# Weight casts spread over the whole attention, seven weight tiles loaded for block 0, and a ninth weight tile that holds the next expert's last quarter

## The diff under test

All 160 casts (128 of W1, 32 of W2's quarter 0) are spread evenly over slots 30 on of attention; before, 128 + 12 were in attention, 12 behind its last loads and 8 in block 1. Small buffers of gating move into the pool, which grows to seven tiles, and seven of block 0's tiles are loaded during the last pair of heads, where it was six. All blocks read W2's quarter 0 as bf16. The buffer of w_o goes: w_o is loaded into the first W1 buffer after the last block's use of it. In its place stands a ninth tile, `ahead`, beside the buffer of W2's quarter 3. In the first block of an expert it is loaded with quarter 3 of the next expert, and in each of blocks 1 to 16 VectorE copies 8192 columns into the quarter's buffer, from an address that a register gives: from `ahead` where the expert is new, else from the buffer itself. GpSimd waits for that copy before it goes on to the loads of the next block.

```diff
...
-ROUTE_STEPS = 13
+ROUTE_STEPS = 15
 NXA = 16
 NXO = 8
+NAH = 16
 NQ1 = 4
 NCAST = 4 * NQ1 * NE
-NC2A, NC2B = 12, 20
-NC2L = 8
-CAST_FROM = 60
+NCAST2 = 32
+CAST_FROM = 30
...
-        s0, s1 = u0 + CAST_FROM, u0 + per * (NPAIR - 1) - 30
-        at = [(s0 + k * (s1 - s0) // NCAST, 1, k) for k in range(NCAST)]
-        s0 = u0 + per * 4
-        at += [(s0 + k * (s1 - s0) // NC2A, 2, k) for k in range(NC2A)]
-        for ci, (s, layer, k) in enumerate(sorted(at)):
-            self.slots[s].items.append(("cast", ci, layer, k))
+        s0, s1 = u0 + CAST_FROM, u0 + per * (NPAIR - 1) - 12
+        for ci in range(NCAST + NCAST2):
+            layer, k = (1, ci) if ci < NCAST else (2, ci - NCAST)
+            self.slots[s0 + ci * (s1 - s0) // (NCAST + NCAST2)].items.append(("cast", ci, layer, k))
...
+    ws32 = [E(nc.sbuf_tensor(f"mws32{h}", [128, NB], I32)) for h in range(2)]
+    new32 = E(nc.sbuf_tensor("mnew32", [128, NB], I32))
...
-    pool = E(nc.sbuf_tensor("pool", [128, 53504], BF16))
+    pool = E(nc.sbuf_tensor("pool", [128, 7 * 8192], BF16))
...
+    rmsb = carve(2 * D).bitcast(F32)
+    Lg, Ld, eg, t128 = [carve(256).bitcast(F32) for i in range(4)]
+    pt2 = carve(512).bitcast(F32)
+    ohb, ghi, glo = carve(128), carve(8 * NE), carve(8 * NE)
     W1S = [pool[:, q * 8192:(q + 1) * 8192] for q in range(4)]
-    W2S = [pool[:, (4 + q) * 8192:(5 + q) * 8192] for q in range(2)]
-    YSV = [pool[:, 49152 + i * 2 * D:49152 + (i + 1) * 2 * D].bitcast(F32) for i in range(2)]
+    W2S = [pool[:, (4 + q) * 8192:(5 + q) * 8192] for q in range(3)]
...
-                    w.wait_ge(s_cast[i], 16 * ((NCAST + NC2A) // 4))
+                    w.wait_ge(s_cast[i], 16 * ((NCAST + NCAST2) // 4))
...
+                last_cast = g_.to_reg(NE * 256 - 1)
+                for q in range(3):
                     for h in range(2):
-                        g_.indirect_dma_start(W2S[q][:, h * 4096:(h + 1) * 4096], None, w2q[:, :],
+                        g_.indirect_dma_start(W2S[q][:, h * 4096:(h + 1) * 4096], None, (w2q if q else w2qb)[:, :],
                                               IndirectOffsetOnAxis(wh32[h][:, q * NB:q * NB + 1], 0),
-                                              bounds_check=last_half, oob_is_err=False).then_inc(s_gw2[q][h], 16)
-                for k in range(NC2B - NC2L):
-                    cast(NCAST + NC2A + k, 2, NC2A + k)
...
+                    step(v.tensor_scalar(same[:], skip[:], 65536.0, None, ALU.mult))
+                    step(v.tensor_scalar(skip[:], skip[:], -8192.0, 8192.0, ALU.mult, ALU.add))
+                    step(v.tensor_copy(new32[:], skip[:]))
+                    step(v.scalar_tensor_tensor(skip[:], ebl[:], 128.0, same[:], ALU.mult, ALU.add))
...
+                    step(v.tensor_scalar(nb_[:], nb_[:], -1.0, float(NB), ALU.mult, ALU.is_ge))
+                    step(v.scalar_tensor_tensor(same[:], nb_[:], 65536.0, same[:], ALU.mult, ALU.add))
+                    step(v.tensor_scalar(nx[:], nx[:], -1.0, None, ALU.add))
+                    step(v.scalar_tensor_tensor(same[:], nx[:], 128.0, same[:], ALU.mult, ALU.add))
+                    step(v.tensor_scalar(same[:], same[:], rtf[:, RTF_P + 3:RTF_P + 4], None, ALU.add))
+                    for h in range(2):
+                        step(v.tensor_scalar(same[:], same[:], 1.0 if h else 2.0, None, ALU.add if h else ALU.mult))
+                        step(v.tensor_copy(ws32[h][:], same[:]))
...
-        w2s = W2S + [Em(nc.sbuf_tensor(f"mw2{i}", [128, 8 * 1024], BF16))[:] for i in range(2, 4)]
-        wob = Em(nc.sbuf_tensor("mwo", [128, 8 * D], BF16))
+        two = Em(nc.sbuf_tensor("mw23", [128, 2 * 8192], BF16))
+        w2s = W2S + [two[:, 0:8192]]
+        ahead = two[:, 8192:16384]
+        wob = w1s[0]
...
-        ysv = YSV
-
-        XO = [w1s[i // 4].bitcast(F32)[:, (i % 4) * D:(i % 4 + 1) * D] for i in range(NXO)]
+        ysv = [Em(nc.sbuf_tensor(f"mysv{i}", [128, D], F32))[:] for i in range(2)]
+
+        XO = [(w1s[1], ahead)[i // 4].bitcast(F32)[:, (i % 4) * D:(i % 4 + 1) * D] for i in range(NXO)]
...
-                            if tc % 4 == 0:
-                                sy.wait_ge(s_h, 32 * b + 8 * (tc // 4 + 1))
+                            if tc == 0:
+                                sy.wait_ge(s_h, 32 * b + 16)
+                            if tc == 4:
+                                sy.wait_ge(s_w2cp, NAH)
...
                 for b in range(NB):
-                    if b == NB - 3:
-                        g_.dma_start(wob[:], w_o_in).then_inc(s_wol, 16)
                     if b >= 2:
                         g_.wait_ge(s_silu, 32 * (b - 1))
                     g_.indirect_dma_start(b1blk[b % 2][:], None, b1r[:, :],
                                           IndirectOffsetOnAxis(b1i32[:, b:b + 1], 0)).then_inc(s_gb1[b % 2], 16)
-                    for n_, (kind, q) in enumerate(((1, 0), (1, 1), (2, 0), (1, 2), (2, 1), (1, 3), (2, 2), (2, 3))):
-                        if b == 1:
-                            k = NC2A + NC2B - NC2L + n_
-                            g_.wait_ge(s_cast[(NCAST + k) % 4], 16 * ((NCAST + k) // 4))
-                            g_.dma_start(w2qb[k // 2 * 128:k // 2 * 128 + 128, k % 2 * 2048:k % 2 * 2048 + 2048],
-                                         w2q[k // 2 * 128:k // 2 * 128 + 128, k % 2 * 2048:k % 2 * 2048 + 2048]
-                                         ).then_inc(s_cast[(NCAST + k) % 4], 16)
-                        if b == 0 and (kind == 1 or q < 2):
+                    for kind, q in ((1, 0), (1, 1), (2, 0), (1, 2), (2, 1), (1, 3), (2, 2), (2, 3)):
+                        if (b == 0 and (kind == 1 or q < 3)) or (1 <= b <= NAH and (kind, q) == (2, 3)):
                             continue
                         at = IndirectOffsetOnAxis(wi32[:, q * NB + b:q * NB + b + 1], 0)
                         if kind == 1:
@@ -1045,17 +1064,23 @@
                             g_.indirect_dma_start(w1s[q], None, w1qb[:, :], at, bounds_check=last_row,
                                                   oob_is_err=False).then_inc(s_gw1[q], 16)
                         else:
-                            if b == 2 and q == 0:
-                                for i in range(4):
-                                    g_.wait_ge(s_cast[i], 16 * ((NCAST + NC2A + NC2B) // 4))
                             for h in range(2):
                                 if b >= 1:
                                     g_.wait_ge(s_w2d, 8 * (b - 1) + 2 * q + h + 1)
                                 at = IndirectOffsetOnAxis(wh32[h][:, q * NB + b:q * NB + b + 1], 0)
                                 g_.indirect_dma_start(w2s[q][:, h * 4096:(h + 1) * 4096], None,
-                                                      (w2qb if b >= 2 and q == 0 else w2q)[:, :], at,
-                                                      bounds_check=last_cast if b >= 2 and q == 0 else last_half,
+                                                      (w2q if q else w2qb)[:, :], at,
+                                                      bounds_check=last_half if q else last_cast,
                                                       oob_is_err=False).then_inc(s_gw2[q][h], 16)
+                    if b < NAH:
+                        if b >= 1:
+                            g_.wait_ge(s_w2cp, b)
+                        for h in range(2):
+                            g_.indirect_dma_start(ahead[:, h * 4096:(h + 1) * 4096], None, w2q[:, :],
+                                                  IndirectOffsetOnAxis(ws32[h][:, b:b + 1], 0),
+                                                  bounds_check=last_half, oob_is_err=False).then_inc(s_ah[h], 16)
+                g_.wait_ge(s_h, 32 * (NB - 1) + 8)
+                g_.dma_start(wob, w_o_in).then_inc(s_wol, 16)
...
                     for ffc in range(8):
-                        if ffc % 4 == 0:
+                        if ffc % 4 == 0 and q == 3 and 1 <= b <= NAH:
+                            t.wait_ge(s_w2cp, b)
+                        elif ffc % 4 == 0 and q == 3:
+                            t.wait_ge(s_gw2[q][ffc // 4], 16 * (max(b - NAH, 0) + 1))
+                        elif ffc % 4 == 0:
                             t.wait_ge(s_gw2[q][ffc // 4], 16 * (b + 1))
...
+                at_ = v.alloc_register("tile_from")
...
+                    if 1 <= b <= NAH:
+                        v.reg_load(at_, new32[0:1, b:b + 1])
+                        new = v.snap(at_, min_val=0, max_val=8192)
+                        v.wait_ge(s_w2d, 8 * b)
+                        for h in range(2):
+                            v.wait_ge(s_ah[h], 16 * b)
+                        v.tensor_copy(w2s[3], two[:, ds(new, 8192)]).then_inc(s_w2cp, 1)
...
```

More of the change, by code:

```diff
@@ L4 @@
 import concourse.mybir as mybir
-from concourse.bass import IndirectOffsetOnAxis
+from concourse.bass import IndirectOffsetOnAxis, ds
 from concourse.bass_utils import run_bass_kernel_spmd
@@ L340, in _build @@
```

(50 more changed lines are left out.)

## The program it belongs to

```python
xn = _layernorm(x)
# attention, 16 heads of 64, causal
q, k, v = split(reshape(xn @ w_qkv))
attn = softmax(where(causal, q @ k.T / sqrt(1024), -1e30))
a = (attn @ v) @ w_o
# experts: 8 of them, width 4096, each token goes to one
xr = xn * rsqrt(mean(xn * xn) + 1e-6) * rms_w
scores = softmax(xr @ gate_w.T)
for e in range(8):
    h = silu(xr @ W1[e] + b1[e])
    ye = h @ W2[e] + b2[e]
    out = where(argmax(scores) == e, ye, out)
x + a + out * max(scores)
```

## Baseline

| | us |
|---|---|
| median of 3 runs | 2523.41 |
| the three runs | 2465.23, 2523.41, 2524.97 |
| the profiled execution | 2469.49 |
| its span (core 5, the slowest) | 2467.9 |
| spans of the eight cores | 2425.5 to 2467.9 |
| TensorE busy, share of the span | 2217.7, 90% |
| ScalarE busy | 1465.8, 59% |
| VectorE busy | 697.7, 28% |
| GpSimd busy | 418.3, 17% |
| chain that ended last: DMA mw<-w2q | 11% of the span |

### One profiled run, no edit

How to read it: one execution, slowest core, us unless ns; L and a number is a source line. 1 busy time by engine, 2 the same in 40 slices (tenths; PEclk the granted TensorE clock), 3 DMA queues, 4 the chain that set the end, 5 groups by cost and what they waited for, 6 DMA issues and landing times. The chain is left out here.

```text
span 2467.9 us, 65524 instructions; the slowest of 8 cores (2425.5 to 2467.9 us)
## 1 busy us (share of the span) xinstructions
PE 2217.7 (90%) x25768; PEld 1436.5 (58%) x25768; DVE 697.7 (28%) x1716; ACT 1465.8 (59%) x1975; POOL 418.3 (17%) x504
## 2 busy tenths in 40 slices
PE   5999999999999999998999987796888888989798
PEld 3666656666655556655665644564665655756563
DVE  4765434455434223232232221200000000000006
ACT  5567876677776888877887899432332332433230
POOL 0000000000001200000000010252333333434322
PEclk9887878889887999999999999899989989999899
DMA  9656479868757999999989588678984948568429
GB/s 251 218 182 179 87 160 213 202 142 186 191 110 169 230 144 171 179 148 168 176 133 168 128 203 106 95 174 203 271 252 82 254 113 251 176 148 254 102 88 341
DMA packets 113840, 434.70 MB, mean 176 GB/s; under 512 B 36352, under 2 KB 37104, under 8 KB 89096
## 3 DMA queue, kind: packets, MB, share of 16 engines
q0 software_dynamic: 68400, 239.58, 51.5%
q1 hardware_dynamic: 45144, 190.92, 25.7%
HBM read 871.55 MB, written 135.53 MB: 408 GB/s over the span
## 5 line engine op out<-in xcount | busy, mean ns | idle before, releaser
L684 ACT ACTIVATE apt<-pss 128x1024 bf16<-128x1024 f32 (+1 forms) x1120 | 1100.9, 1005 | 329.8 <-PE pss L559 297.3
L1150 ACT ACTIVATE mhs<-mph,mb 128x128 bf16<-128x128 f32 x736 | 269.2, 368 | 555.9 <-PE mph L1079 500.0
L1079 PE MATMUL mph<-mxt,pool 128*128 128x128 bf16 x5888 | 355.3, 222 | 33.1 <-DMA pool<-w1qb,mwi 26.5
L1079 PEld LDWEIGHTS mph<-mxt,pool 128*128 128x128 bf16 x5888 | 346.3, 100 | 54.9 <-issue 42.0
L612 PE MATMUL psj<-pool 128*128 128x128 bf16 x4096 | 328.4, 231 | 8.8 <-DVE pool L766 4.0
L604 PE MATMUL psj<-pool 128*128 128x512 bf16 x1024 | 322.9, 416 | 7.4 <-DMA pool<-xnt_sp 3.8
L612 PEld LDWEIGHTS psj<-pool 128*128 128x128 bf16 x4096 | 250.9, 103 | 111.8 <-issue 108.4
L578 PEld LDWEIGHTS pso<-avp,apt 128*128 128x128 bf16 x4352 | 197.7, 100 | 116.7 <-issue 88.2
L437 POOL DMA_DIRECT2D w1qb<-w1q x128 | 67.8, 529 | 1153.6 <-PE pso L578 1153.6
L578 PE MATMUL pso<-avp,apt 128*128 128x65 bf16 x4352 | 236.8, 198 | 25.2 <-issue 9.4
L578 PEld LDWEIGHTS pso<-pool,apt 128*128 128x128 bf16 x4352 | 205.1, 101 | 88.5 <-issue 54.9
(11 more groups left out here) (134 smaller groups left out, 1480.1 us busy)
## 6 DMA issues: line engine op xcount, KB each, us to landing
pool<-xnt_sp SPq DMA_DIRECT2D x78, 1024.0 KB, 10.8
w1qb<-w1q POOLq DMA_DIRECT2D x128, 512.0 KB, 10.8
pool<-x_str SPq DMA_DIRECT2D x66, 512.0 KB, 7.5
xnt_sp<-pool SPq DMA_DIRECT2D x16, 1024.0 KB, 7.5
w2qb<-w2q POOLq DMA_DIRECT2D x32, 512.0 KB, 16.7
OT<-x_str SPq DMA_DIRECT2D x30, 512.0 KB, 5.5
ysort_sp<-pool SPq DMA_DIRECT2D x23, 512.0 KB
out<-pool SPq DMA_DIRECT2D x16, 512.0 KB, 10.0
```

The costliest lines, as they stand in the source:

```text
L684: s.activation(PT[u % NPT][:].rearrange("p (h q) -> p h q", h=2)[:, :, 0:n], ps_s[u % 2][:].rearrange("p (h q) -> p h q", h=2)[:, :, 0:n], ...
L1079: ins = t.matmul(ps_h[nh % 4][:, 0:128], w1s[q][:, dc * 1024 + ffc * 128:dc * 1024 + ffc * 128 + 128], xsT[b % 2][:, dc * 128:(dc + 1) * 128],
L1150: s.activation(hsl[q][:, ffc * 128:(ffc + 1) * 128], ps_h[nh % 4][:, 0:128], AF.Silu, bias=b1blk[b % 2][:, q * 8 + ffc:q * 8 + ffc + 1]).t ...
```

## A guess before measuring

It took TensorE's waits for a new expert's tile loads to bound the expert stage; 20 + 12 - 5, about 27 us off 2467.9, and predicted 2443 us, range 2405 to 2500.

## On the chip

The kernel now needs 2.3% more time.

The changed kernel takes 2529.84 us (median of 4 runs, 2514.86 to 2558.68) against 2496.97 us for the kernel before in 4 runs; the ratio of the undisturbed runs is 1.0231, 95% interval 1.0128 to 1.0333, which leaves out two slow executions before (2523.41 and 2524.97 us) and one after (2558.68 us). It is slower by 2.3%, and the interval leaves open whether by more than 2%. The profiled execution took 2514.86 us, with a span of 2513.3 us on core 1.

The account below looks back on a forecast made before the run.

Parts of the forecast that it names:

- What bounds the expert stage: Expert stage: TensorE is the working engine, interrupted by loads of a new expert's tiles, 99 us of waits in all.
- Some 70 us of rush, a tile is worth about 9 us, five times 4 us is 20 us: Changes of expert, blocks 1 to 16: the ninth tile saves about 9 us of queue, part comes back, 20 us net.
- The rival: Expert stage: copying 8192 columns takes about 10 us, delaying every next rush; kernel about 2480 us; no separate chance given.
- A seventh early tile and no casts left there should give 12 us: Start of the expert stage, block 0's load chain: about one tile, 9 us, and some 3 us behind it saved.
- 20 more casts in attention, which waits for no weights: 5 us lost: Attention: 20 more casts there cost 5 us, since attention waits for no weights.

## Review

### Why the prediction was wrong

The prediction was 2443 us, with a range of 2405 to 2500: about 27 us saved, made of 20 us at the changes of expert, 12 us at the start of the expert stage, and 5 us lost in attention. Measured were 2529.84 us as the median and 2.3% more than before. The main cause is the place of one wait. GpSimd, which issues the weight loads, holds them all until VectorE has copied the ninth tile, and so the next block's first load starts 12.2 us behind the block's start in place of 4.5 us. With the tile, its copy and the hold taken out and all else left as changed, the kernel is level with the one before (ratio 1.0007); with tile and copy kept, but wait and load moved behind the next block's first two W1 tiles, it is 1.3% faster (ratio 0.9867). On cores 4 to 7 the hold about used up what the tile saved: they ended at 2452 to 2467 us, and the slowest core of the kernel before at 2467.9 us. On cores 0 to 3, which set the time, stretches came on top in which ScalarE did not work though its input was ready, and they ended at 2473 to 2513 us.

**What bounds the expert stage** was right: TensorE waits at each change of expert for a rush of tile loads. The tile also does what it is for: TensorE waited 36.0 us for quarter 3 on core 1 with the tile off and 4.3 us with it on.

**"Some 70 us of rush, a tile is worth about 9 us, five times 4 us is 20 us"** is the step that failed. What the tile saves was not over-estimated: with the tile loaded behind the next block's first two W1 tiles, the expert stage fell from 817 and 820 us (tile off) to 775 and 763 us on the two cores where ScalarE had no such gaps, 42 and 57 us, which is 8 to 11 us for each of five changes. But what comes back was sized far too small. The prediction named the hold and allowed about 5 of a tile's 9 us for it and for quarter 2 together. The hold alone starts every rush 7.7 us later: the copy ends at 7.6 us, since VectorE first handles the next block's input, and three more issues of about 1.3 us each go ahead of the first W1 tile. With neither tile nor copy and that hold alone put in, the stage was 21 to 27 us longer on the cores where ScalarE had no gaps, more than the whole 20 us that were to be saved. Between the hold at the copy and the hold moved behind two W1 tiles lie some 65 us of stage, with gaps and without (830 to 841 us against 763 to 775 without, 848 to 875 against 772 to 817 with them).

**The rival had the right mechanism on a wrong condition.** It said that a copy of 8192 columns at the rate of the PSUM copy, about 10 us, would delay every rush, for 2480 us. The copy took 2.29 us, so the condition was false; the delay came all the same, from where the copy stands in VectorE's order and from the issues behind it. By the Trainium skill ("VectorE: DVE Perf Modes", The perf-mode tier table) a 16-bit `tensor_copy` within SBUF runs in the 4x mode and one with f32 or PSUM doesn't. The trace agrees: 8192 columns in 2294 ns is 3.6 a nanosecond, 1024 columns of f32 out of PSUM in 1225 ns is 0.8.

**A term that the prediction did not have** is ScalarE. Behind the hold GpSimd issues seven indirect loads back to back, and on half of the chip's cores ScalarE doesn't start activations whose input is ready, for up to 5.7 us at a time on core 1. TensorE's wait for it rose from 9.3 to 56.4 us on core 1. As an estimate they cost some 26 to 28 us a core: the stage lasted 862 us on the average of the cores with gaps against 836 on those without in the changed kernel, and 880 against 852 with the hold alone. They don't need the copy or its traffic, since the hold alone brought 92.5 us of this wait on core 4, in a kernel of 2521.64 us. They don't need the hold either: with the tile loaded later core 0 waited 58.9 us for ScalarE, and in an execution of 2585.13 us of the kernel with nothing but the casts moved, two cores had gaps of 245 and 258 us. Why they come, and why only on some cores, is open.

**"A seventh early tile and no casts left there should give 12 us"** held in size, but not for the reason given first. From the start of the stage to the end of block 2 core 1 took 113 us before and 98 after, 15 us less. With the casts alone moved and six early tiles the first three blocks took 90 to 105 us on cores 0 to 3, with seven tiles 90 to 110: the gain is that of the casts.

**"20 more casts in attention, which waits for no weights: 5 us lost"** is the second term that was mis-sized. It is right that attention waits for no weights, but it re-reads its normalised input from DRAM through queues that are already nearly full. With the casts' schedule alone changed, the expert stage started at 1538 to 1551 us on cores 0 to 3, like the changed kernel's 1544 to 1561, where the kernel before had 1509 to 1522; with the 32 casts of W2 left out and quarter 0 read as f32, it started at 1462 to 1481. On core 1 that is 36 us lost in place of 5. The loss lies in the second to fourth of the eight pairs of heads (the fifth starts 39 to 50 us later), where one cast per 5.9 slots of the plan took the place of one per 7.0 and the DMA share had been 0.81 to 0.98 before. The Trainium skill ("DMA: Bandwidth & Descriptors", Issuing engines are not separate DMA queues) says that transfers from different issuing engines end up on the same 16 DMA engines and interleave. The trace agrees: the re-reads are issued by SyncE and the casts by GpSimd, and on core 0 the median landing of a re-read took 12.7 us before, 14.3 us in the changed kernel and 7.6 us without the W2 casts. TensorE's wait for the re-reads went from 7.9 to 17.8 us on core 1. That explains 10 of the 36 us; in the window where the loss begins the granted clock was also lower, 0.92 in place of 0.96, and how the rest divides is not shown.

The 36 us lost in attention are no cause of the 2.3%, though they stand in core 1's sum: the same casts shorten the expert stage, and the kernel with nothing but the casts moved was level with the one before (ratio 0.9997). What is left over is the ninth tile as it was issued.

### What to carry to other kernels

An early load is worth only what its issue order leaves of it: before adding a wait to the engine that issues the transfers, ask which transfers stand behind it and how late they will start, also in the blocks where the new load moves nothing. Here the same tile made the kernel 2.3% slower or 1.3% faster, depending on whether the next block's first two tiles went ahead of it. And background work in a stage whose DMA share is near 1.0 isn't free just because the stage waits for no weights: the variant without the W2 casts was the fastest measured in attention, by about 2 to 3 us for each cast left out.

### What the runs showed of the hardware

- While GpSimd issued indirect loads back to back (one each 1.3 us), ScalarE at times did not start activations whose input was ready: gaps of up to 6.5 us (with the hold alone, core 5), which the profile lays to "remote" or "another core or an unknown queue". In the changed kernel's trace they came on cores 0 to 3 and not on 4 to 7, with the hold alone on 4 to 7 and not on 0 to 3. The total of such gaps (over 0.7 us, with input ready), on the cores that had them, was 87 to 98 us in the changed kernel, 36 to 46 us before, 27 to 33 us with the tile off, 50 to 109 us with the tile loaded later, and 86 to 160 us with the hold alone. With the casts alone moved it was 245 and 258 us on two cores of an execution that took 2585.13 us. The cause is open.
- An indirect load that moves nothing still took GpSimd about 1 us (1.00 and 0.99 us with the hold alone, every index out of bounds) and its place in the order: in the changed kernel two loads of the ninth tile and the one of the bias put 3.9 us between the copy's release and the first W1 tile.
